# Causal attention between two FP4 feed-forwards: mask added by VectorE with the row maximum, row sums from a column of ones

## What was changed

- The mask is no longer a matmul. A float32 tile `above` (128 x 512, zero but for 3.0e38 above the diagonal of its last block) is added to the scores by VectorE in the instruction that takes the row's extreme; that instruction also writes the masked scores to a new SBUF tile `masked`. The product of the weights is negated, so the extreme is a minimum and needs no negation.
- The exponential reads `masked` in place of the bank, without a row sum. The bank is free when VectorE has read it.
- `av` has a column of ones; the products have 129 columns and their last column is the row sum. Four of them don't fit in one bank, so the fourth goes to `b_d`. Two reciprocals read the sums from PSUM ahead of the final addition, in place of one.
- ScalarE copies `probsT` ahead of the copies of the next sequence, and normalises the second half of the rows one part later; VectorE does one rounding operation (`x_take_magic`) one part later.
- At the start, GpSimd clears one float32 tile of 128 x 512 in place of two bf16 tiles of 128 x 128, and makes one triangle or diagonal less.

```diff
-        ident_b = sb("ident_b", [P, P], BF16)
-        causal = sb("causal", [P, P], BF16)
+        above = sb("above", [P, T * P])
-        av = sb("av", [P, 2, T, D])
+        av = sb("av", [P, 2, T, D + 1])
+        masked = sb("masked", [P, 2, T * P])
-        rowsum = sb("rowsum", [P, 2, T])
+        MR = D + 1
+        def mixed_rows(par, i):
+            return b_g[:, par, i * MR:(i + 1) * MR] if i < T - 1 else b_d[:, par * MR:(par + 1) * MR]

# ScalarE
-                    s.activation(w_qk[:, :], b_d[:, 0:P], ACT.Copy, scale=float(D) ** -0.5).then_inc(s_qkc, 1)
+                    s.activation(w_qk[:, :], b_d[:, 0:P], ACT.Copy, scale=-float(D) ** -0.5).then_inc(s_qkc, 1)
...
-                        if i == 0 and k >= 2:
-                            act.wait_ge(s_rinv, b - 1)
-                        s.activation(probs[:, i % 2, 0:w], b_s[:, i % 2, 0:w], ACT.Exp, bias=nmax[:, i:i + 1],
-                                     accum_out=rowsum[:, k % 2, i:i + 1]).then_inc(s_exp, 1)
+                        s.activation(probs[:, i % 2, 0:w], masked[:, i % 2, 0:w], ACT.Exp, bias=nmax[:, i:i + 1],
+                                     scale=-1.0).then_inc(s_exp, 1)
+                    if i in (2, 3) and seq(k):
+                        probs_copy(n - 1, i - 1, k == 0 and i == 2)
                     if seq(k + 1):
...
-                            s.activation(av[:, nxt, :, :], b_x[:, :].rearrange("p (t d) -> p t d", t=T),
+                            s.activation(av[:, nxt, :, 0:D], b_x[:, :].rearrange("p (t d) -> p t d", t=T),
                                          ACT.Copy).then_inc(s_av, 1)
-                    if i in (2, 3) and seq(k):
-                        probs_copy(n - 1, i - 1, k == 0 and i == 2)
...
-                    if i == 2 and ahead(k - 2):
+                    if i == 3 and ahead(k - 2):
                         x_normalise(B + b - 2, b - 2, k % 2, (2, 3))

# VectorE
-            def add_mixed(b, par):
+            def add_mixed(b, par, k):
                 dve.wait_ge(s_o, 4 * b + 4)
+                if k >= 3:
+                    dve.wait_ge(s_att, b - 1)
+                v.reciprocal(rinv[:, par, 0:T - 1],
+                             b_g[:, par, 0:(T - 1) * MR].rearrange("p (t c) -> p t c", c=MR)[:, :, D])
+                v.reciprocal(rinv[:, par, T - 1:T], b_d[:, par * MR + D:(par + 1) * MR]).then_inc(s_rinv, 1)
                 dve.wait_ge(s_rinv, b + 1)
...
-                        if k > 0:
-                            dve.wait_ge(s_exp, n - 3)
+                        if k > 0 or i >= 2:
+                            dve.wait_ge(s_exp, n - 1)
...
-                        v.tensor_reduce(nmax[:, i:i + 1], b_s[:, i % 2, 0:(i + 1) * P], AX.X, ALU.max,
-                                        negate=True).then_inc(s_nmax, 1)
+                        v.tensor_tensor_reduce(masked[:, i % 2, 0:(i + 1) * P], b_s[:, i % 2, 0:(i + 1) * P],
+                                               above[:, (T - 1 - i) * P:], 1.0, 3.0e38, ALU.add, ALU.min,
+                                               nmax[:, i:i + 1]).then_inc(s_nmax, 1)
...
-                    if i == 1 and seq(k - 1):
-                        v.reciprocal(rinv[:, par, :], rowsum[:, par, :]).then_inc(s_rinv, 1)
...
-                    if i == 2 and ahead(k - 4):
+                    if i == 3 and ahead(k - 4):
                         x_take_magic(B + b - 4)

# TensorE
                 if not first:
-                    pe.wait_ge(s_exp, n - 1)
+                    pe.wait_ge(s_nmax, n - 1)
-                t_.matmul(b_s[:, i % 2, 0:w], aqT[:, par, i * P:(i + 1) * P], anT[:, par, 0:w], start=True, stop=False)
-                t_.matmul(b_s[:, i % 2, i * P:w], ident_b[:, :], causal[:, :], start=False,
+                t_.matmul(b_s[:, i % 2, 0:w], aqT[:, par, i * P:(i + 1) * P], anT[:, par, 0:w], start=True,
                           stop=True).then_inc(s_sc, 1)
...
-                    last = t_.matmul(b_g[:, par, i * P:(i + 1) * P], probsT[:, i % 2, c * P:(c + 1) * P],
+                    last = t_.matmul(mixed_rows(par, i), probsT[:, i % 2, c * P:(c + 1) * P],
                                      av[:, par, c, :], start=(c == 0), stop=(c == i))
```

More of the change, by code:

```diff
@@ L399, in _ @@
             g.memset(ident[:, :], 0.0).then_inc(s_const, 1)
-            g.memset(ident_b[:, :], 0.0).then_inc(s_const, 1)
-            g.memset(causal[:, :], 0.0).then_inc(s_const, 1)
+            g.memset(above[:, :], 0.0).then_inc(s_const, 1)
             g.memset(hq[:, :, :, F:], 0.0).then_inc(s_const, 1)
[L403 to L408, removed]
+            pool.wait_ge(s_const, 7)
+            g.affine_select(out=ident[:, :], in_=ident[:, :], compare_op=ALU.not_equal, fill=1.0, base=0,
                             pattern=[[-1, P]], channel_multiplier=1).then_inc(s_const, 1)
+            g.affine_select(out=above[:, (T - 1) * P:], in_=above[:, (T - 1) * P:], compare_op=ALU.is_ge, fill=3.0e38,
+                            base=0, pattern=[[-1, P]], channel_multiplier=1).then_inc(s_const, 1)
+            g.memset(av[:, :, :, D:], 1.0).then_inc(s_const, 1)
             def w_quotient(m):
@@ L670, in h_square @@
                 elif bank == "scores":
-                    act.wait_ge(s_exp, 4 * B)
+                    act.wait_ge(s_nmax, 4 * B)
                 else:
@@ L1071, in add_mixed @@
                     row = resid[:, bass.ds(b * T + t, 1), :].rearrange("p t d -> p (t d)")
-                    last = v.scalar_tensor_tensor(row, b_g[:, par, t * P:(t + 1) * P], rinv[:, par, t:t + 1], row,
+                    last = v.scalar_tensor_tensor(row, mixed_rows(par, t)[:, 0:D], rinv[:, par, t:t + 1], row,
                                                   ALU.mult, ALU.add)
@@ L1085, in att_step @@
                         dve.wait_ge(s_sc, n + 1)
-                        if k > 0:
-                            dve.wait_ge(s_exp, n - 3)
+                        if k > 0 or i >= 2:
+                            dve.wait_ge(s_exp, n - 1)
                         if i == 1 and seq(k + 2):
                             dve.wait_ge(att_norm.s_stats, b + 3)
-                        v.tensor_reduce(nmax[:, i:i + 1], b_s[:, i % 2, 0:(i + 1) * P], AX.X, ALU.max,
-                                        negate=True).then_inc(s_nmax, 1)
+                        if k == 0 and i == 0:
+                            dve.wait_ge(s_const, 9)
+                        v.tensor_tensor_reduce(masked[:, i % 2, 0:(i + 1) * P], b_s[:, i % 2, 0:(i + 1) * P],
+                                               above[:, (T - 1 - i) * P:], 1.0, 3.0e38, ALU.add, ALU.min,
+                                               nmax[:, i:i + 1]).then_inc(s_nmax, 1)
                     elif i == 1 and seq(k + 2):
@@ L1115, in att_step @@
                     if i == 2 and seq(k - 1):
-                        add_mixed(b - 1, (k - 1) % 2)
-                    if i == 2 and ahead(k - 4):
+                        add_mixed(b - 1, (k - 1) % 2, k)
+                    if i == 3 and ahead(k - 4):
                         x_take_magic(B + b - 4)
@@ L1148, in _ @@
             t_ = nc.tensor
-            pe.wait_ge(s_const, 11)
+            pe.wait_ge(s_const, 10)
             def w_transpose(m):
@@ L1316, in probs_transpose, with mix @@
                 last.then_inc(s_pT, 1)
-            def mix(n, i, par, b, first):
+            def mix(n, i, par, b, first, first_last=False):
                 copied(b, i)
@@ L1323, in mix @@
                         pe.wait_ge(s_att, b - 1)
+                if i == T - 1 and first_last:
+                    pe.wait_ge(s_ffn, B)
                 for c in range(i + 1):
-                    last = t_.matmul(b_g[:, par, i * P:(i + 1) * P], probsT[:, i % 2, c * P:(c + 1) * P],
+                    last = t_.matmul(mixed_rows(par, i), probsT[:, i % 2, c * P:(c + 1) * P],
                                      av[:, par, c, :], start=(c == 0), stop=(c == i))
@@ L1349, in att_step @@
                     if i < 2 and seq(k - 1):
-                        mix(n - 2, i + 2, (k - 1) % 2, b - 1, False)
+                        mix(n - 2, i + 2, (k - 1) % 2, b - 1, False, k == 1)
                     elif i >= 2 and seq(k):
```

## The computation

```python
x = x + 0.5 * ffn(layernorm(x), w_gate, w_up, w_down)
x = x + attn(layernorm(x), W_q, W_k, W_v)
x = x + 0.5 * ffn(layernorm(x), w_gate, w_up, w_down)

def attn(x, W_q, W_k, W_v):
    q, k, v = x @ W_q, x @ W_k, x @ W_v
    scores = einsum('bqd,bkd->bqk', q, k) / sqrt(128)
    scores = where(triu(ones((n, n)), k=1), -inf, scores)
    return einsum('bqk,bkd->bqd', softmax(scores), v)
```

## Baseline

| | |
|---|---|
| time, median of 3 runs (lowest to highest) | 280.44 us (280.08 to 281.56) |
| the profiled execution: time, span | 279.99 us, 278.1 us |
| TensorE (PE) matmuls busy | 241.2 us, 87% |
| VectorE (DVE) busy | 223.0 us, 80% |
| GpSimd (POOL) busy | 202.7 us, 73% |
| ScalarE (ACT) busy | 180.6 us, 65% |
| granted TensorE clock, mean | 0.982 |

### Its profile

How to read it: one execution, slowest core, us unless ns; L and a number is a source line. 1 busy time by engine, 2 the same in 40 slices (tenths; PEclk the granted TensorE clock), 3 DMA queues, 4 the chain that set the end, 5 groups by cost and what they waited for, 6 DMA issues and landing times.

```text
span 278.1 us, 5248 instructions
## 1 busy us (share of the span) xinstructions
PE 241.2 (87%) x1451; PEld 183.9 (66%) x1451; DVE 223.0 (80%) x569; ACT 180.6 (65%) x414; POOL 202.7 (73%) x275
## 2 busy tenths in 40 slices
PE   0591969999999999999999999978789899999995
PEld 0460557777777769877787676854367567667684
DVE  3887899999999967527777897568999898987884
ACT  2564476777777564765577977874649658757562
POOL 3667497977979997444658699536788998996682
PEclk9997799999999999999999999999799999999999
DMA  7700000000000000000000000000000110110104
GB/s 186 222 0 1 0 2 2 0 1 0 0 0 2 1 0 2 0 0 4 1 2 1 1 2 0 2 1 1 0 2 0 39 40 0 40 38 2 38 0 116
DMA packets 7423, 5.23 MB, mean 19 GB/s; under 512 B 294, under 2 KB 6630, under 8 KB 7398
## 3 DMA queue, kind: packets, MB, share of 16 engines
q1 hardware_dynamic: 6459, 4.38, 5.6%
q10 hardware_dynamic: 939, 0.56, 0.7%
HBM read 2.83 MB, written 2.10 MB: 18 GB/s over the span
## 4 chain that ended last, share of the span: by engine, by line
PE 37%; POOL 18%; issue 17%; DVE 17%; ACT 8%; DMA 1%; DVEq 0%; ACTq 0%; POOLq 0%
PE b_d L1258 8%; PE b_g L1209 6%; PE b_s L1299 4%; PE b_u L1219 3%; PE b_g L1325 3%; POOL xq L472 3%; DVE hid L911 3%; POOL hq L498 2%; ACT xn L620 2%; DVE ffn_norm_stats L880 2%; PE b_g L1233 2%; DVE h_ngrid L962 2%; PE b_d L1254 2%; PE b_x L1192 2%; POOL late_xq L472 2%
## 5 line engine op out<-in xcount | busy, mean ns | idle before, releaser
L1209 PE MATMUL b_g<-wguT,xqT 128*128 128x352 f32 x128 | 46.5, 485 | 6.9 <-ACT hqT L688 4.3
L1258 PE MATMUL b_d<-wdT,hqT 128*128 128x128 f32 x372 | 50.5, 277 | 0.8 <-ACT hqT L688 0.7
L498 POOL TENSOR_TENSOR hq<-h_ngrid,h_nscale 128x352 f32<-128x352 f32 x63 | 48.3, 787 | 2.7 <-DVE h_ngrid L962 2.2
L479 POOL TENSOR_TENSOR h_v<-hid,h_inv 128x704 f32<-128x704 f32 x31 | 43.1, 1389 | 9.3 <-DVE h_inv L933 8.9
L1258 PEld LDWEIGHTS b_d<-wdT,hqT 128*128 128x128 f32 x372 | 45.8, 191 | 3.7 <-ACT hqT L688 0.8
L1219 PE MATMUL b_u<-wguT,xqT 128*128 128x352 f32 x128 | 44.4, 470 | 1.9 <-DVE hid L911 1.9
L688 ACT ACTIVATE hqT<-b_g 128x384 f32<-128x384 f32 x64 | 27.8, 487 | 12.9 <-PE b_g L1233 12.9
L1209 PEld LDWEIGHTS b_g<-wguT,xqT 128*128 128x128 f32 x128 | 22.6, 195 | 19.2 <-ACT hqT L688 7.2
L911 DVE TENSOR_TENSOR hid<-sg,b_u 128x704 f32<-128x704 f32 x32 | 27.7, 866 | 7.5 <-PE b_u L1219 6.3
L1219 PEld LDWEIGHTS b_u<-wguT,xqT 128*128 128x128 f32 x128 | 23.5, 194 | 15.3 <-DVE hid L911 4.5
L620 ACT ACTIVATE xn<-resid,ffn_norm_nmean_rstd,ffn_norm_rstd 128x128 f32<-128x128 f32 (+1 forms) x64 | 26.8, 484 | 8.5 <-POOL ffn_norm_nmean_rstd L445 8.5
(11 more groups left out here) (123 smaller groups left out, 473.8 us busy)
## 6 DMA issues: line engine op xcount, KB each, us to landing
out<-resid SPq DMA_DIRECT2D x7, 256.0 KB, 2.7
resid<-L_attn_x SPq DMA_DIRECT2D x2, 256.0 KB, 5.1
w_gate_raw<-L_ffn_w_gate ACTq DMA_DIRECT2D x1, 176.0 KB
w_up_raw<-L_ffn_w_up SPq DMA_DIRECT2D x1, 176.0 KB
w_down_raw<-L_ffn_w_down ACTq DMA_DIRECT2D x1, 176.0 KB, 5.3
out<-resid SPq DMA_DIRECT2D x1, 128.0 KB, 2.3
out<-resid SPq DMA_DIRECT2D x2, 64.0 KB, 1.6
qkv_raw<-L_attn_W_q ACTq DMA_DIRECT2D x1, 64.0 KB, 4.4
```

The lines of the kernel that those rows point to most:

```text
L479: g.tensor_tensor(h_v4[:, j, :].rearrange("p (n k) -> p n k", k=BLOCK), hid[:, j, :, :].rearrange("p t (n k) -> p (t n) k", k=BLOCK), h_in ...
L498: g.tensor_tensor(hq[:, j, t, 0:F].rearrange("p (n k) -> p n k", k=BLOCK), h_ngrid[:, j, t * F:(t + 1) * F].rearrange("p (n k) -> p n k", ...
L1209: last = t_.matmul(b_g[:, t, 0:F], xqT[:, par, c * P:(c + 1) * P], wguT[:, 0, :], start=True, stop=True)
L1258: last = t_.matmul(at, hqT[0:r, t, c * P:(c + 1) * P], wdT[0:r, c, :], start=not start and not before_last and c == 0, stop=(c == FC - 1))
```

## A guess before measuring

TensorE was taken to nearly bound the attention steps, with VectorE becoming second limit in later ones. Gains of 3.9 us at best, less about 2.3 us given back, left 1.6 us: 280.4 to 278.8 us, range 276.0 to 282.0 us.

## Measured

Run time went down by 1.1%.

| | before | after |
|---|---|---|
| median | 280.64 us (280.08 to 281.56, 6 runs) | 277.85 us (277.24 to 278.27, 6 runs) |
| the profiled execution: time, span | 279.99 us, 278.1 us | 277.87 us, 276.1 us |
| TensorE matmuls busy | 241.2 us | 240.6 us |
| VectorE busy | 223.0 us | 226.5 us |
| ScalarE busy | 180.6 us | 179.1 us |

The ratio of the times is 0.9886, with a 95% interval of 0.9867 to 0.9906: the kernel is faster by 1.1%, which is 3.2 us of 280.6, and by the interval between 2.6 and 3.7. The two medians of the table differ by 2.79 us or 1.0%, which lies inside it. The time lies within the forecast range.

The account below looks back on a forecast made before the run.

Parts of the forecast that it names:

- the forecast of 1.6 us: Whole kernel: gain left from 3.9 us at best after about 2.3 us given back, 280.4 to 278.8 us.
- The mask matmuls, at most 1.9 us: TensorE, attention steps: four mask matmuls a step removed, 32 in all at 0.06 us each, 1.9 us at most.
- The wait of the scores for the exponential, at most 2.0 us: TensorE, about five later steps: wait of 0.40 us for an earlier part's exponential removed, up to 2.0 us.
- VectorE's added work, 0.5 us a step: VectorE, attention steps: masking pass as long as the maximum; accumulator reads and one reciprocal add 0.5 us a step.
- The danger named for the other side: VectorE: masking pass 0.3 us longer than the maximum, 1.2 us more a step, about 284 us; slower by over 0.5%: chance 0.22.
- VectorE as the second limit in the later steps: Later attention steps: about 0.3 us idle left on VectorE, so it takes back most of the gain.
- The forecast's 2.3 us for what is given back to VectorE and the last addition: Attention steps and final addition: about 2.3 us of the 3.9 us lost to VectorE and the longer last addition.
- ScalarE's accumulator reads, said to shorten the way to the probabilities: ScalarE, attention steps: four accumulator reads of 0.20 us removed, 0.8 us a step, shortening the way from maximum to probabilities.
- the two gains: TensorE, attention steps: removed mask matmuls (1.9 us at most) and removed waits for the exponential (up to 2.0 us).

## Review

### Why the forecast of 278.8 us held, and where its sum was wrong

The forecast was 278.8 us and faster; measured were 277.85 us against 280.64, a ratio of 0.9886 (0.9867 to 0.9906), which stands for a gain of 3.2 us. The main cause: the change takes waits and mask matmuls off TensorE in the attention steps, and it does so by two means of like size. One is the masking pass of VectorE, which removes the 32 mask matmuls (1.3 us) and frees the score banks early (1.0 us). The other is the new order of work on ScalarE and VectorE, about half of the gain: alone on the kernel before, the three reorderings brought 1.3 us (279.88 us), and with them undone the changed kernel lost 2.1 of its 3.2 us (279.85 us). Seven attention steps, read from the traces, are shorter by 2.72 us; the reorderings alone bring 1.37 us of it, and undoing them loses 1.92. In the kernel before TensorE had five marked waits ahead of scores for an exponential, 1.76 us together; in the changed kernel it has none.

- **The reorderings were missing from the sum.** This is the step that failed: the forecast of 1.6 us counted removed matmuls, waits and added small operations, and gave no term at all to the copies, the normalising and the rounding operation that changed places. Where they pay depends on the step. In the second and third of the seven steps it is ScalarE's order alone, since VectorE's rounding operation doesn't run yet: moving the normalising behind the exponential of 512 columns, and the copy of the probabilities ahead of other copies, brought 1.18 us there on the kernel before, and undoing both cost 0.82 us in the changed kernel. Undone one by one, they cost 0.36 us and nothing in these two steps, 0.59 and 0.20 us over all seven, and neither cost is told from nothing in the times. In the last step it is the rounding operation: put back in its old place alone, ahead of the maximum of 512 columns, it held that maximum up by 0.60 us and with it the exponential and transposes for which TensorE waits. The seven steps became 0.87 us longer, 0.81 of it in the last one: 0.60 us of waiting and 0.21 us of slower transposes, as TensorE's clock fell there in the traced execution. By the times it cost 1.4 us (a ratio of 0.9937 for 0.9886), which takes in about 0.7 us more from that fall in the execution that was traced.
- **The mask matmuls, at most 1.9 us: right in kind, 1.3 us in size.** With matmuls on zeros in their place again the kernel took 279.40 us, and the first step went from 7.68 back to 7.98 us. Their busy time of 0.22 us each was misleading; the distance to the next matmul gave the price, 0.06 us, and it was paid where TensorE never waits: 0.85 us in the first three steps, 0.25 in the later four.
- **The wait of the scores for the exponential, at most 2.0 us: right in kind, 1.0 us in size.** The forecast took five waits of 0.40 us; the trace of before has five of 0.18 to 0.51, 1.76 us together. With only this wait put back the kernel took 278.96 us, and 0.97 us more over the seven steps. The forecast put the whole wait down to the early release, but in the second and third step the new order on ScalarE removes it without that.
- **VectorE's added work, 0.5 us a step: near.** The masking pass took 479 ns in the mean over its four widths, the plain maximum 477; the accumulator read takes 0.08 us; VectorE was busy 3.5 us more over 8 steps, 0.44 us each. The danger named for the other side, a pass 0.3 us longer, did not come. The Trainium skill, VectorE: DVE Perf Modes, section Two Vector instructions with no wait between them, says that an operation with an accumulator output is two instructions; the trace agrees, the second being that 0.08 us.
- **VectorE as the second limit in the later steps: partly seen.** It was busy 7.74 of 8.00 us in one of them, and the fourth to sixth steps took 8.11 to 9.11 us while the first three came to 7.68 to 7.72. The costs of the three undoings (mask matmuls, held banks, old order) add up in the first three steps: 0.85 + 0.48 + 0.82 = 2.15 us against a gain of 2.08. In the later four they come to 0.25 + 0.49 + 1.10 = 1.84 us against a gain of 0.64, so they don't add up there. The fourth step, in which VectorE's rounding operation and GpSimd's work beside it are drawn out, is 0.52 us longer than before, and the fourth to sixth together gain only 0.29 us (25.87 for 26.16); in the seven kernels that put one thing or all reorderings back they take 25.91 to 26.35 us whatever was put back. The forecast's 2.3 us for what is given back to VectorE and the last addition was not worked out from rows; of it, the last addition is 0.28 us. That VectorE sets the length of the fourth to sixth steps was not tested by any kernel; the waits that the trace marks on TensorE there are for GpSimd (0.21 and 0.54 us), which was busy 8.44 of 9.00 us from 160 to 169 us, so GpSimd is a rival that stays open.
- **ScalarE's accumulator reads, said to shorten the way to the probabilities: not told from nothing.** Put back, all 32 of them, over 6 us of ScalarE's work, left the time at 278.09 us, within the uncertainty of 277.85, and made the seven steps 0.50 us longer.

So without its missing term the forecast's mechanism brings what the changed kernel with the old order shows, 1.1 us (ratio 0.9961), against the 1.6 us that were forecast. The direction was right for reasons that were in part right. That the time came out only 1 us from the forecast owes much to a range of 6 us and to errors against each other: the two gains were taken at their most, 3.9 us for a measured 2.3, a large part of that was given back by judgement, and about 2 us from the reorderings were left out.

### What to carry to other kernels

On an engine that works in order, ask of every operation that isn't needed soon whether it stands ahead of one that starts a chain for another engine: a rounding operation of 0.68 us ahead of a maximum cost 0.60 us in one step, and a normalising of 0.87 us ahead of an exponential, with a copy behind others, cost 0.82 us in two, while 32 removed matmuls were worth 1.10 us in seven. Test moves on one engine together as well as one by one: the two on ScalarE cost 0.82 us in two steps when undone together and 0.36 when undone singly. Look for a price step by step, since a mean over steps with different limits hides where it is paid. Give each moved line of a diff its own term in the sum, by the wait that ends behind it, even where it adds and removes no work. Price a matmul by the distance to the next one, and the gain of a freed buffer by the steps in which its wait is seen.

### What the hardware showed besides

- VectorE and GpSimd can hold each other up. `x_ngrid` (two float32 inputs in SBUF, 128 x 512) took 0.68 us alone and 1.48 us when it began 0.10 us behind a GpSimd operation of 1.04 us; the next GpSimd operation, begun beside it, took 1.37 us for 1.04. The masking pass, one of whose inputs is in PSUM, stayed at 0.69 us for 512 columns even where it lay wholly inside GpSimd's `an_scaled` (from 139.32 us on, inside 139.07 to 140.11), and none of the 32 passes took longer than 0.692 us. One pass of 384 columns, at 179.27 us, took 0.56 us where the others took 0.49 to 0.52; its cause is open. The Trainium skill, GPSIMD Engine Reference, section 1, Specifications, says that GpSimd shares its SBUF interfaces with VectorE and contends with instructions that have two SBUF inputs; these rows agree. Moving the operation away from GpSimd's removed the long ones but lost more by delaying the maximum.
- TensorE's clock is not told by one idle time. From 110 us to the last matmuls the granted clock falls just once in eight of the ten traces, for about 4 us, and not at all in the other two. With the rounding operation put back the fall came behind a wait of 1.63 us: the granted clock was 0.61 and 0.54 over two stretches of 2 us, and 14 records of products took 3.42 us of busy time in place of 1.99. With all three reorderings undone the same wait was also 1.63 us, and the granted clock stayed at 1.00 there and afterwards. In the changed kernel the fall came behind a wait of 1.86 us that ended at 195.70 us.
- A fall of the clock need not cost time. The one at the end of the attention delayed the final addition by 1.05 us. The ones at 196 to 204 us left no mark: with one, the seven kernels take 90.37 to 90.68 us from the start of the final addition to the end, and 90.59 and 90.65 us without.
